# Block transposes on VectorE, and gain, shift and gelu in one ScalarE operation, in a Fourier tokenizer ahead of a transformer block

## The diff under test

In the first and middle passes VectorE only multiplies by the reciprocal root. It then transposes the chunk in blocks of 32x32 (`turned`), so that channels lie on the partitions; ScalarE applies gain, shift and gelu (first pass: identity) in one operation with a scale and a bias per partition (`channels`) and writes into the tile that is stored, with a step of 16 elements between neighbours; VectorE transposes the blocks back for the forward transform (`pixels`), reading with that step. `to_channels` is gone from TensorE. The convolution takes its weights from the loaded tile with a step of 16. The store of a pair is four transfers instead of one. The forward transform uses two banks (TP and TC) in turn. The orders of the first and middle passes are new. In the last pass a VectorE transpose takes the place of TensorE's and of the copy, and the third dense product gets bank TC. The load of the tokens into the block follows the new order of the pixels, with half as many transfers.

```diff
-            e.dma_start(act_d[n], act_out[p][:, :]).then_inc(st_a[p], 16)
+            rows = act_out[p][:, :].rearrange("p (q f) -> p q f", q=4)
+            for b in range(4):
+                e.dma_start(act_d[n][:, :, b].rearrange("q c f -> c q f"), rows[C * b:C * b + C]).then_inc(st_a[p], 16)
...
# pe_mid
-                for u in range(4):
-                    b = 4 * j + u
-                    e.matmul(H[j][:, 128 * u:128 * u + 128], act_in[p][:, 128 * b:128 * b + 128],
-                             conv_block[:, :], start=(u == 0), stop=False, skip_group_check=True)
+                taps = act_in[p][:, :].rearrange("p (x j r) -> p j r x", j=4, r=4)[:, j]
+                rows = H[j][:, :].rearrange("p (q r c) -> p r q c", q=4, r=4)
+                for r in range(4):
+                    e.matmul(rows[:, r], taps[:, r], conv_block[:, :], start=(r == 0), stop=False, skip_group_check=True)
...
-            def to_channels(c, q, k):
-                e.wait_ge(px_ready, c + 1)
-                at_least(e, act_ready, c)
-                for u in range(4):
-                    mm = e.transpose(TC[:, 128 * u:128 * u + 128], act_px[k % 2][:, 128 * u:128 * u + 128],
-                                     const("ident"))
-                mm.then_inc(tc_ready, 1)
...
# act_mid
+            def channels(c, q, k, stored):
+                e.wait_ge(ut_ready, c + 1)
+                if k == 0:
+                    at_least(e, st_a[q], 64 * stored)
+                e.activation(act_out[q][:, :].rearrange("p (q x j r) -> p j q r x", q=4, x=32, j=4)[:, k],
+                             ut[k % 2][:, :].rearrange("p (q r x) -> p q r x", q=4, r=4), ACT.Gelu, bias=shift_col[:, 0:1],
+                             scale=gain_col[:, 0:1]).then_inc(act_ready, 1)
...
# dve_mid
-                e.wait_ge(unit_ready, c + 1)
-                e.tensor_tensor(rows, rows, gain_row[:, :].unsqueeze(1).to_broadcast([128, 16, C]),
-                                ALU.mult).then_inc(scaled, 1)
-                e.wait_ge(scaled, c + 1)
-                e.tensor_tensor(rows, rows, shift_row[:, :].unsqueeze(1).to_broadcast([128, 16, C]),
-                                ALU.add).then_inc(affine_ready, 1)
-
-            if back:
-                normal(g0 - 2, 2)
-                normal(g0 - 1, 3)
-            for j in range(4):
-                if front and j == 2:
-                    normal(g0, 0)
-                if front and j % 2 == 0:
-                    variance(j)
-                    variance(j + 1)
-                if front and j == 3:
-                    normal(g0 + 1, 1)
+            def turned(c, k):
+                e.wait_ge(unit_ready, c + 1)
+                at_least(e, act_ready, c - 1)
+                e.transpose(ut[k % 2][:, :], unit[k % 2][:, :]).then_inc(ut_ready, 1)
+
+            def pixels(c, q, k):
+                e.wait_ge(act_ready, c + 1)
+                at_least(e, fx_done, c - 1)
+                e.transpose(act_px[k % 2][:, :].rearrange("p (q r x) -> p q r x", q=4, r=4),
+                            act_out[q][:, :].rearrange("p (q x j r) -> p j q r x", q=4, x=32, j=4)[:, k]).then_inc(px_ready, 1)
+
+            if front:
+                variance(g0, 0)
+            if back:
+                turned(g0 - 1, 3)
+            if front:
+                variance(g0 + 1, 1)
+            if back:
+                pixels(g0 - 2, 1 - p, 2)
+                pixels(g0 - 1, 1 - p, 3)
+            if front:
+                normal(g0, 0)
+                variance(g0 + 2, 2)
+                turned(g0, 0)
+                variance(g0 + 3, 3)
+                normal(g0 + 1, 1)
+                turned(g0 + 1, 1)
+                pixels(g0, p, 0)
+                normal(g0 + 2, 2)
+                pixels(g0 + 1, p, 1)
+                turned(g0 + 2, 2)
+                normal(g0 + 3, 3)
...
# dve_first, the new order
+            if back2:
+                normal(g0 - 6, 2)
+                turned(g0 - 6, 2)
+                pixels(g0 - 7, p, 1)
+                normal(g0 - 5, 3)
+                turned(g0 - 5, 3)
+                pixels(g0 - 6, p, 2)
...
# pe_last and dve_last
-                    mm = e.matmul(H[2][32 * w:32 * w + 32, :], fc3_pad[:, :], dense2[w][:, :],
+                    mm = e.matmul(TC[32 * w:32 * w + 32, :], fc3_pad[:, :], dense2[w][:, :],
...
-                e.tensor_copy(act_out[q][:, 512 * k:512 * k + 512], TC[:, :]).then_inc(act_ready, 1)
+                e.transpose(act_out[q][:, 512 * k:512 * k + 512], unit[k % 2][:, :]).then_inc(act_ready, 1)
...
# build_block
-                            e.dma_start(by_token(h_in[at:at + 4, :])[:, :, 1:T], h0_rows[g][a, u, i]).then_inc(rows_in, 16)
+                            e.dma_start(by_token(h_in[at:at + 16, :])[:, :, t:t + S // 2], h0_rows[g][a, i, :, :, v])\
+                                .then_inc(rows_in, 16)
```

More of the change, by code:

```diff
@@ L117, in const @@
             return table[0:r, a:b]
-        act_d = nc.dram_tensor("act_scratch", (pairs, 128, PX), F32).ap()
+        act_d = nc.dram_tensor("act_scratch", (pairs, 4, C, 4, CH), F32).ap()
         x_d = nc.dram_tensor("spectrum_in", (NI, NY, 4 * C * NK), F32).ap()
@@ L154, in build_tokenizer @@
         rstd = [sb(f"rstd{k}", [128, 16]) for k in range(4)]
-        gain_row = sb("gain_row", [128, C])
-        shift_row = sb("shift_row", [128, C])
+        gain_col = sb("gain_col", [128, 1])
+        shift_col = sb("shift_col", [128, 1])
+        ut = [sb(f"ut{p}", [128, CH]) for p in range(2)]
         act_px = [sb(f"act_px{p}", [128, CH]) for p in range(2)]
@@ L354, in forward_y @@
                 mm.then_inc(f2_done, 1)
+            if back:
+                lift(g0 - 2, 1 - p, 2)
+            if back2:
+                forward_x(g0 - 7, 1, it - 2)
             if front:
                 images_turned()
-            if back2:
-                to_channels(g0 - 5, 3)
-                forward_x(3, it - 2)
             if back:
                 lift(g0 - 1, 1 - p, 3)
+            if back2:
+                forward_x(g0 - 6, 2, it - 2)
             if front:
-                e.wait_ge(v_ready, 2 * it + 2)
                 lift(g0, p, 0)
-            if back:
-                to_channels(g0 - 4, 0)
-                forward_x(0, it - 1)
+            if back2:
+                forward_x(g0 - 5, 3, it - 2)
+            if front:
+                lift(g0 + 1, p, 1)
             if back2:
@@ L371, in pe_first @@
             if back:
-                to_channels(g0 - 3, 1)
-                forward_x(1, it - 1)
+                forward_x(g0 - 4, 0, it - 1)
             if back2:
                 forward_y(it - 2)
[L376 to L382, removed]
         def act_first(e, P, p, front, back, back2):
@@ L386, in act_first, with images_out @@
             g0 = 4 * it
+            def images_out():
+                for u in range(2):
+                    e.wait_ge(a_done, 2 * it + u + 1)
+                    e.activation(image_t[p][0:96, 128 * u:128 * u + 128], M[u][0:96, 0:128],
+                                 ACT.Copy).then_inc(v_ready, 1)
             def squares(c, j):
@@ L408, in spectrum @@
                 e.wait_ge(f2_done, pr + 1)
-                at_least(e, st_x[q], stored)
+                at_least(e, st_x[q], 32 * stored)
                 e.activation(f2_sb[q][:, :], M[1][0:112, 0:16 * T26], ACT.Copy).then_inc(f2_ready, 1)
[L412 to L416, removed]
+            if back2:
+                channels(g0 - 6, p, 2, P - 1)
+            if back:
+                squares(g0 - 2, 2)
+            if back2:
+                gather(0, it - 2)
             if front:
[L419 to L422, removed]
+                images_out()
             if back2:
-                channels_out(g0 - 5, p, 3)
-                gather(1, it - 2)
+                channels(g0 - 5, p, 3, P - 1)
             if back:
                 squares(g0 - 1, 3)
+                channels(g0 - 4, 1 - p, 0, P if p else P - 1)
             if front:
                 squares(g0, 0)
-            if back:
-                channels_out(g0 - 4, 1 - p, 0)
+            if back2:
+                gather(1, it - 2)
+            if front:
+                squares(g0 + 1, 1)
             if back2:
@@ L435, in act_first @@
             if back:
[L436 to L439, removed]
+                channels(g0 - 3, 1 - p, 1, P if p else P - 1)
             if back2:
[L441 to L445, removed]
+                spectrum(p, it - 2, P - 1)
         def dve_first(e, P, p, front, back, back2):
@@ L456, in normal @@
             def normal(c, k):
-                rows = unit[k % 2][:, :].rearrange("p (y c) -> p y c", c=C)
                 e.wait_ge(rstd_ready, c + 1)
-                at_least(e, px_ready, c - 1)
-                e.tensor_tensor(rows, H[k][:, :].rearrange("p (y c) -> p y c", c=C),
+                at_least(e, ut_ready, c - 1)
+                e.tensor_tensor(unit[k % 2][:, :].rearrange("p (y c) -> p y c", c=C),
```

(120 more changed lines are left out.)

151 lines of the change are left out of this document (56 added, 95 removed).

## The computation

```python
h = layer_norm(x @ fc0_w + fc0_b, ln0_g, ln0_b)            # 128 x 64 x 64 x 32
for i in range(4):
    x1 = spectral_conv(h, w1[i], w2[i])                    # rfft2, 12 x 24 modes mixed over channels, irfft2
    x2 = einsum('bchw,oc->bohw', h, conv_w[i]) + conv_b[i]
    h = layer_norm(x1 + x2, ln_g[i], ln_b[i])              # over the 32 channels
    if i < 3:
        h = gelu(h)
h = gelu(h @ fc1_w + fc1_b)
h = gelu(h @ fc2_w + fc2_b)
tokens = (h @ fc3_w + fc3_b)[..., 0]                       # 128 x 64 x 64
out = block(concatenate([cls_tok, tokens]))
```

## Where the time went without the edit

| what | value |
|---|---|
| time, median of three runs | 7286.9 us |
| span of the profiled execution | 7283.7 us |
| TensorE busy | 6646.5 us (91%) |
| VectorE busy | 4623.6 us (63%) |
| ScalarE busy | 4419.8 us (61%) |
| GpSimd busy | 3747.0 us (51%) |
| power on GpSimd (line 958) | 1280 times, 2899 ns each |
| mean granted TensorE clock | 0.955 of full speed |

### Profiler output for the unedited kernel

One profiled execution on the slowest core, in us unless ns is written; L12 is line 12 of the kernel. 1 busy time (PEld: TensorE's weight loads), 2 busy tenths in 40 slices (PEclk: granted clock), 3 DMA queues, 4 the chain that ended last, 5 costly groups with the idle time before them and its releaser, 6 DMA issues. The chain is left out here.

```text
span 7283.7 us, 138664 instructions
## 1 busy us (share of the span) xinstructions
PE 6646.5 (91%) x43858; PEld 4046.1 (56%) x43858; DVE 4623.6 (63%) x7185; ACT 4419.8 (61%) x8385; POOL 3747.0 (51%) x1364
## 2 busy tenths in 40 slices
PE   8999899999899999899999899999999578888888
PEld 3444566666666666666666544444444255555555
DVE  8999577777477776577776333333333477777774
ACT  5666467666466666576665577777777444444443
POOL 8999277787278786377875244444444100000000
PEclk9999999999899999999999999999999778888888
DMA  2333455554555554555554311111111333333330
GB/s 98 111 114 111 174 163 166 167 166 160 179 167 166 165 169 157 184 167 167 165 167 163 108 54 49 48 48 49 53 48 48 101 84 75 75 75 75 75 75 3
DMA packets 595494, 835.11 MB, mean 115 GB/s; under 512 B 450408, under 2 KB 491496, under 8 KB 529768
## 3 DMA queue, kind: packets, MB, share of 16 engines
q1 hardware_dynamic: 595432, 834.33, 36.7%
HBM read 477.60 MB, written 356.58 MB: 115 GB/s over the span
## 5 line engine op out<-in xcount | busy, mean ns | idle before, releaser
L958 POOL TENSOR_TENSOR sb_rstd<-sb_var,sb_minus_half 128x16 f32<-128x16 f32 x1280 | 3690.1, 2899 | 2007.9 <-DVE sb_var L909 1010.7
L700 DVE TENSOR_TENSOR sb_unit<-H,sb_rstd 128x512 f32<-128x512 f32 x768 | 528.9, 689 | 684.4 <-POOL sb_rstd L958 546.2
L517 PE MATMUL H<-sb_conv_block,sb_act_in 128*128 128x128 f32 x6144 | 826.6, 283 | 8.8 <-DVE sb_unit L700 6.7
L517 PEld LDWEIGHTS H<-sb_conv_block,sb_act_in 128*128 128x128 f32 x6144 | 732.6, 192 | 124.6 <-issue 115.4
L622 ACT ACTIVATE sb_act_px<-sb_unit 128x512 f32<-128x512 f32 x768 | 483.9, 630 | 493.6 <-DVE sb_unit L706 493.5
L2329 POOL TENSOR_TENSOR blk_pos<-blk_pos,blk_mag 128x260 f32<-128x260 f32 x32 | 23.1, 743 | 1307.9 <-ACT blk_mag L1987 1307.9
L645 ACT ACTIVATE sb_act_out<-TC 128x512 f32<-128x512 f32 x768 | 447.7, 583 | 181.7 <-PE TC L532 181.7
L921 DVE COPY sb_act_out<-TC 128x512 f32<-128x512 f32 x256 | 177.0, 691 | 595.4 <-PE TC L767 595.4
L784 PE MATMUL M<-sb_dense,sb_fc_w 128*64 128x512 f32 x2048 | 521.5, 608 | 30.5 <-ACT sb_dense L867 25.5
L703 DVE TENSOR_TENSOR sb_unit<-sb_unit,sb_gain_row 128x512 f32<-128x512 f32 x768 | 531.4, 692 | 26.2
L706 DVE TENSOR_TENSOR sb_unit<-sb_unit,sb_shift_row 128x512 f32<-128x512 f32 x768 | 531.4, 692 | 26.1
(11 more groups left out here) (276 smaller groups left out, 12747.1 us busy)
## 6 DMA issues: line engine op xcount, KB each, us to landing
act_scratch<-sb_act_out SPq DMA_DIRECT2D x256, 1024.0 KB, 3.9
sb_act_in<-act_scratch SPq DMA_DIRECT2D x256, 1024.0 KB, 5.3
spectrum_in<-sb_f_sb SPq DMA_DIRECT2D x512, 78.0 KB, 1.8
sb_x_in<-spectrum_in SPq DMA_DIRECT2D x48, 832.0 KB, 4.4
spectrum_out<-sb_y_sb SPq DMA_DIRECT2D x48, 832.0 KB, 4.6
sb_z_in<-spectrum_out SPq DMA_DIRECT2D x512, 78.0 KB, 5.1
blk_rows_b<-scan_rows SPq DMA_DIRECT2D x128, 260.0 KB, 6.3
blk_rows_bb<-scan_rows SPq DMA_DIRECT2D x128, 260.0 KB, 7.2
```

The lines of the kernel that those rows point to most:

```text
L517: e.matmul(H[j][:, 128 * u:128 * u + 128], act_in[p][:, 128 * b:128 * b + 128], conv_block[:, :], start=(u == 0), stop=False, skip_group_c ...
L700: e.tensor_tensor(rows, H[k][:, :].rearrange("p (y c) -> p y c", c=C), rstd[k][:, :].unsqueeze(2).to_broadcast([128, 16, C]), ALU.mult).th ...
L958: e.tensor_tensor(rstd[j][:, :], var[j][:, :], minus_half[:, :], ALU.pow).then_inc(rstd_ready, 1)
```

## Expected

The prediction took GpSimd's powers to bound the first and middle passes, and TensorE the last. Its sum was 7287 - 270 (middle) - 120 (last) + 30 (first) = about 6925 us, with 8 chances in 10 between 6780 and 7080.

## Timing with the edit

Run time went up by 8.0%.

The changed kernel takes 7872.1 us (median of four runs, 7862.9 to 7885.1) against 7286.9 us: ratio 1.0803, 95% interval 1.0787 to 1.0818. The profiled execution took 7883.3 us. A pair of images is the unit that each pass's loop works on, 64 in a pass.

| stage | before, us | after, us | difference |
|---|---|---|---|
| first pass, to the first load of the mixing | 779.8 | 912.8 | +133.0 |
| mixing and the three middle passes, to the first product of the last pass | 3303.0 | 3609.1 | +306.1 |
| last pass, to the first copy of the block | 1649.1 | 1804.1 | +155.0 |
| transformer block | 1551.8 | 1557.3 | +5.5 |

What follows compares the result with a forecast made beforehand.

Steps and rivals of the forecast that it cites:

- The strided weights: Middle passes: slower convolution weight loads take back up to 1.8 us of TensorE's 2.5 us saved a pair; last pass, about 0.6.
- The loop through GpSimd: Middle passes: powers set the pace; two operations leave the gap, period 14.49 to about 13.1 us, gain 270 us.
- VectorE's strided transposes: Middle passes: VectorE keeps 16 operations a pair, eight of them transposes, four reading strided; 12 us of work, inside the period.
- ScalarE's strided write: Middle passes: gain and shift move into ScalarE's gelu; the prediction states no time for its write.
- The first pass: First pass: bounded by the same powers, 740 of 782 us, which stay; strided reads cost 0.5 us a pair, 30 us lost.
- The last pass: Last pass: TensorE, busy 1460 of 1570 us, loses 2.5 us a pair, gives 0.6 to strided loads; gain 120 us.
- The rival named as the strongest: VectorE's strided transposes take about 1.5 us, its work passes 14 us a pair; near 7520 us; chance of slower 0.06.
- the term that the sum had already put down as small: Strided convolution weight loads on TensorE: up to 1.8 us a pair in middle passes, about 0.6 in the last.

## Afterwards

### Why the prediction was wrong

The forecast was 6925 us, faster by 5%; the time was 7872 us, slower by 8%. The main cause is one term, mis-sized: the weights of the 1x1 convolution, which the change reads with a step of 16 elements. With these weights read packed and nothing else altered, the changed kernel took 7219 us: 653 us back, more than the 585 us that the change had lost. (That kernel, like the others with packed operands below, takes the pixels in another order than the reference; it prices the step.) A pair of images is the unit of each pass's loop, 64 in a pass, and TensorE does 32 convolution products in one.

- **The strided weights (wrong size, and taken as slack).** The prediction allowed 56 ns more per load, from a strided load of another operation, a transpose, 197 ns against 141. That made up to 1.8 us a pair, and the step said that TensorE, freed of 2.5 us of transposes, still gains. For the same 32 loads it put 0.6 us into the last pass, with no reason for the lower figure. Measured, the load went from 192 to 311 ns and the convolution instruction from 134 to 240 ns of TensorE time, 32 of them a pair: 3.4 us. TensorE, "nearly full" as the prediction itself had it, thus lost 0.9 us net a pair, and the middle pair rose from 14.5 to 16.2 us. Of the other 0.8 us, 0.5 are idle time of TensorE, which rose from 0.4 to 0.9 us a pair, all of it now waiting for ScalarE's copy of the forward transform (33 us in 37 pairs); why that wait grew was not tried, and 0.3 us were not split further. Faster ScalarE and VectorE operations alone gave back 15 of the 306 us lost there. The 56 ns were read from a transpose, and they are not a product's price: that transpose had a step of 13 elements, and with that step a convolution product's load took 357 ns, 165 more than packed. The granted clock was 1.00 in a stretch of middle passes after the change, so it is not the clock. The product's writing to PSUM in runs of 32, the other half of that edit, is not it either: written in one run, the kernel took 7869 us, and with packed weights sixteen products written in runs of 32 took 2.05 us, as before the change.
- **The loop through GpSimd (right, and hidden).** The prediction read that four powers, one multiplication and one variance would make a period of about 13.1 us. With the convolution's weights and the ScalarE and VectorE operands all packed, the trace shows 12.90 us and a gap of 1.41 us, and mixing and middle passes take 3008 us instead of 3303 (the whole kernel 6992 us): 295 us gained, against 270 forecast. In the change as made, TensorE's 16.2 us lie over it.
- **VectorE's strided transposes (right size).** The prediction had 12 us of VectorE work a pair. With 0.69 (variance), 0.66 (multiply), 0.70 and 1.03 us (the two transposes), four times each, it is 12.3. The four transposes that read with a step are the slow ones, as it had them.
- **ScalarE's strided write (not priced).** The one operation for gain, shift and gelu took 1.25 us, and 0.81 once it wrote packed; gelu alone took 0.63 before. Together with the second transpose, packing it gave 72 us while the weights were strided, and 227 us once they were packed: a cost off the path comes onto it when the first limit goes.
- **The first pass (wrong size).** Forecast 30 us lost, measured 133. With ScalarE's write and VectorE's second read packed, it came down from 913 to 852 us, against 780 before. In a pass that stays 72 us longer with everything packed, the trace shows a ring of waits in 600 us: TensorE's lift products (from pixels to 32 channels) wait 89 us for VectorE's multiplication, the variance 98 us for ScalarE's square, and GpSimd 57 us for the variance, where it had waited 3 us before. TensorE's granted clock is 0.80 there and was 1.00, and a lift product lasts 754 ns and not 632. Extra transposes to keep TensorE busy raised the clock only to 0.84, left a lift product at 762 ns and made the pass 91 us longer, so which of order and clock comes first is open.
- **The last pass (wrong).** Forecast 120 us gained, measured 155 lost. With packed weights it gained 60: the transposes and the copy's hop did come off, at half the value given to them, and the strided weights took 1804.1 - 1589.5 = 214.6 us: 3.35 us a pair where the prediction had 0.6.

The range, up to 7080 us, had no room for this, since the one strided row was the only price that the prediction had for such a load. The rival named as the strongest, VectorE's transposes at 1.5 us, did not occur; the side on which the time ended was reached by the term that the sum had already put down as small.

### What to carry to other kernels

Before a layout is changed, list every instruction that will read or write the tile with a step, and price each by a row of the same kind of instruction on the same engine; where an engine is nearly full, 0.1 us more on its commonest instruction can outweigh a whole removed operation. A step that can't be avoided belongs where there is slack, or should be kept short: for the convolution's weights here, a step of 2 float32 elements cost as good as nothing (196 ns a load against 192), and one of 4 cost 137 ns more. Removing a cost shows its full gain only after the other limit is gone as well (72 us or 227 us for the same two operations), so cuts should be tried together and alone.

### What the runs showed of the hardware

- Loading 128 float32 columns of weights for a product took, in the median (the granted clock was 1.00 in a stretch of either pass measured), 192 ns at a step of 1 element, 196 at 2, 261 at 3, 329 at 4, 337 at 8, 357 at 13, 326 at 15 and 311 at 16. The data of a TensorE transpose, 128 columns by the same kind of instruction, took 141 ns packed and 197 at a step of 13. The Trainium skill, page "Advanced Engine Details and Errata", section "SBUF Cachelines", tells of lines of 16 bytes that need at least two hits each for full speed; the trace agrees, with 196 ns at a step of 2 elements, where two share a line, and 329 at 4, where none do.
- Writing a product to PSUM in four runs of 32 float32 elements cost nothing here: 7872 against 7869 us (one run) for the kernel, and 2.05 us for sixteen products either way where the weights are packed. The Trainium skill, page "Advanced Engine Details and Errata", section "PSUM Cachelines", says that any pattern which isn't contiguous slows matmuls significantly, and asks that every two neighbours lie together. Runs of 32 meet the second, and the slowing that the first tells of did not show.
- A VectorE transpose of 128x512 float32 in 32x32 blocks lasted 0.70 us packed, as long as an elementwise operation of that size (0.69), and 1.03 us when it read with a step of 64 bytes.
- ScalarE's 128x512 operation lasted 0.81 us written packed and 1.25 us written with a step of 64 bytes.
